# Two attention layers on eight cores: another order of PSUM banks for the output projection's first blocks

## The edit

The banks of the eight output blocks were W0, W1, W2, S0, S1, S2, W0, W1. Now they are the two work banks that do not hold the denominators of head 6, then the bank that does, and the rest as before: W1, W2, W0, S0, S1, S2, W0, W1. VectorE gets two kinds of waits besides: the second piece of a reciprocal of denominators waits for the same semaphore as the first, and the normalization of every head but the last waits until the head's values have all been accumulated.

```diff
 OUT_ITEMS = [(m, n) for m in range(KT) for n in range(HALVES)]
-OUT_BANK = dict(zip(OUT_ITEMS, [W0, W1, W2, S0, S1, S2, W0, W1]))
+DEN_BANK = PLACES["den", LAST - 1, 0]
+OTHER_BANKS = [b for b in WORK_BANKS if b != DEN_BANK]
+OUT_BANK = dict(zip(OUT_ITEMS, OTHER_BANKS + [DEN_BANK] + SCORE_BANKS + [W0, W1]))
 AHEAD = OUT_ITEMS[:5]
...
             def reciprocal(layer, h, piece):
-                if piece == 0:
-
-                    dve.wait_ge(act_drained, upto("act", layer, ("den", h, 0)))
+                dve.wait_ge(act_drained, upto("act", layer, ("den", h, 0)))
                 cols = slice(piece * P, (piece + 1) * P)
                 v.reciprocal(dens[:, cols], dens[:, cols]).then_inc(recips_made, 1)
 
             def normalize(layer, h):
 
+                if h != LAST:
+                    dve.wait_ge(values_used, steps(layer, h, JT - 1))
                 if h == LAST:
                     dve.wait_ge(last_recips, layer + 1)
                 elif h >= SPREAD:
```

## What the kernel has to compute

```python
def layer(x):                       # x: (8, 512, 32, 32)
    h = group_norm(x, gamma, beta)  # 32 groups
    q, k, v = project(h)            # 512 -> 3 * 512, 8 heads of 64
    attn = softmax(q @ k.T / 8)     # 1024 x 1024 per head
    out = attn @ v
    return x + project_out(out) + bias
```

## Baseline

| | before |
|---|---|
| median of 3 runs (lowest to highest) | 526.4 us (525.86 to 526.49) |
| profiled execution, its own time | 525.78 us |
| span of its slowest core, core 0 | 524.1 us |
| TensorE (PE) busy | 515.7 us, 98% |
| VectorE (DVE) busy | 379.5 us, 72% |
| ScalarE (ACT) busy | 299.0 us, 57% |
| GpSimd (POOL) busy | 256.9 us, 49% |
| share of PE in the chain that ended last | 95% |
| share of DVE in that chain | 2% |

### One profiled run, no edit

One profiled execution on the slowest core, in us unless ns is written; L12 is line 12 of the kernel. 1 busy time (PEld: TensorE's weight loads), 2 busy tenths in 40 slices (PEclk: granted clock), 3 DMA queues, 4 the chain that ended last, 5 costly groups with the idle time before them and its releaser, 6 DMA issues.

```text
span 524.1 us, 6507 instructions; the slowest of 8 cores (521.7 to 524.1 us)
## 1 busy us (share of the span) xinstructions
PE 515.7 (98%) x2229; PEld 324.1 (62%) x2229; DVE 379.5 (72%) x583; ACT 299.0 (57%) x551; POOL 256.9 (49%) x144
## 2 busy tenths in 40 slices
PE   7999999999999999998999999999999999999997
PEld 5488666556655655544788875755566556555565
DVE  5768727886787688767782884588678867985963
ACT  2754579348845874671147736764686569546410
POOL 3810472965397548670062009376908790957000
PEclk9999999999999999998999999999999999999999
DMA  8120000100010100070141001010001000004104
GB/s 231 52 81 0 7 35 21 41 12 10 23 40 17 45 20 1 17 243 3 42 147 54 0 1 41 9 53 1 21 13 49 1 21 18 4 1 133 48 1 160
DMA packets 11264, 22.47 MB, mean 43 GB/s; under 512 B 2400, under 2 KB 5472, under 8 KB 11232
## 3 DMA queue, kind: packets, MB, share of 16 engines
q1 hardware_dynamic: 11088, 21.80, 13.2%
q10 hardware_dynamic: 144, 0.26, 0.1%
HBM read 14.71 MB, written 4.19 MB: 36 GB/s over the span
## 4 chain that ended last, share of the span: by engine, by line
PE 95%; DVE 2%; DMA 1%; issue 1%; ACT 0%; POOL 0%; SPq 0%; ACTq 0%; DVEq 0%; POOLq 0%
PE bank L1088 32%; PE bank L1275 22%; PE bank L1157 13%; PE bank L1259 12%; PE bank L1265 11%; PE bank L1119 3%; DMA x_res<-x 1%; PE bank L1174 1%; DVE recips L1040 1%; PE bank L1162 0%; DVE sum_dve L988 0%; PE bank L1182 0%; DVE stats L872 0%; PE bank L1197 0%; ACT probs L787 0%
## 5 line engine op out<-in xcount | busy, mean ns | idle before, releaser
L846 DVE TENSOR_REDUCE mx<-bank 128x1 f32<-128x512 f32 x256 | 161.9, 685 | 34.3 <-PE bank L1157 33.4
L787 ACT ACTIVATE probs<-bank 128x512 f32<-128x512 f32 x160 | 89.2, 600 | 68.9 <-PE bank L1265 64.1
L652 POOL TENSOR_TENSOR sum_pool<-sum_pool,probs 128x1024 f32<-128x1024 f32 x46 | 110.3, 2397 | 3.1
L1259 PE MATMUL bank<-q_hh,k_lh 128*128 128x512 f32 x256 | 105.1, 411 | 0.0
L1265 PE MATMUL bank<-q_lm,k_h 68*128 68x512 f32 x256 | 101.2, 395 | 0.0
L1157 PE MATMUL bank<-k_lh,q_hh 128*128 128x512 f32 x256 | 90.2, 411 | 0.0
L1275 PE MATMUL bank<-probs,v_sb 128*64 128x512 f32 x320 | 76.6, 602 | 0.0
L787 ACT ACTIVATE x_res<-bank 128x512 f32<-128x512 f32 x96 | 54.0, 599 | 35.9 <-PE bank L1265 35.3
L1259 PEld LDWEIGHTS bank<-q_hh,k_lh 128*128 128x128 f32 x256 | 48.4, 189 | 31.5 <-issue 10.6
L1157 PEld LDWEIGHTS bank<-k_lh,q_hh 128*128 128x128 f32 x256 | 46.2, 189 | 29.6 <-issue 9.0
L652 POOL TENSOR_TENSOR sum_pool<-sum_dve,probs 128x1024 f32<-128x1024 f32 x6 | 14.4, 2395 | 100.8 <-ACT probs L787 100.8
(11 more groups left out here) (90 smaller groups left out, 704.1 us busy)
## 6 DMA issues: line engine op xcount, KB each, us to landing
w_stage<-weights SPq DMA_DIRECT2D x15, 512.0 KB, 4.4
y<-x_res SPq DMA_DIRECT2D x16, 256.0 KB, 2.1
x_res<-x SPq DMA_DIRECT2D x7, 512.0 KB, 8.8
recips<-dens SPq DMA_DIRECT2D x96, 32.0 KB, 1.8
x_res<-y SPq DMA_DIRECT2D x4, 512.0 KB, 6.2
sum_pool<-weights SPq DMA_DIRECT2D x1, 512.0 KB, 11.0
x_res<-x ACTq DMA_DIRECT2D x1, 256.0 KB, 5.7
x_res<-x SPq DMA_DIRECT2D x1, 256.0 KB, 5.5
```

The costliest lines, as they stand in the source:

```text
L652: gp.tensor_tensor(sum_pool[:, :], (sum_dve if first else sum_pool)[:, :], probs_of(layer, h, tile)[:, :], ALU.add).then_inc(adds_pool, 1)
L787: sc.activation(probs_of(layer, h, j)[:, half_of(n)], bank[SCORE_BANKS[g % 3]][:, :], ACT.Exp, scale=SCALE).then_inc(exps_done, 1)
L846: v.reduce_max(mx[:, t, n:n + 1], ps[:, :], axis=AX.X).then_inc(dve_drained, 1)
L1259: mm(out, k_lh[s][:, keys], q_hh[s][:, half], start=True, stop=False)
```

## On the chip

Run time stayed within half a per cent, down by 0.39%.

| | before | after |
|---|---|---|
| median on the same chip | 526.44 us | 524.41 us |
| ratio to before, 95% interval | | 0.9961 (0.9948 to 0.9975) |
| profiled execution, its own time | 525.78 us | 524.31 us |
| span of its slowest core | 524.1 us (core 0) | 522.6 us (core 4) |

A forecast was written before the change was run, and what follows sets the result against it. TensorE's queue was taken to set the time where the change acts. Removing 1.41 us of waiting, plus about 1.7 us of lost clock on core 0, gains the slowest core 1.5 to 2.4 us: 526.4 to 524.5 us, range 523.3 to 525.7.

The forecast's parts named there:

- The wait is a matter of the bank and not of the operands: First layer's first output block: bank W0, read by the last pair's reciprocal, holds it back 1.41 us; second layer has no wait.
- The size of the gap: TensorE before the first layer's first output block: the new banks take away 1.41 us of its time.
- The clock behind the gap: After the gap, core 0's granted clock is 0.57 over 4 us, losing about 1.7 us more; core 1 stays at 1.00.
- The sum by core: Whole spans: core 0 from 524.1 to about 521.0 us, core 4 522.9 to 521.5, core 2 524.0 to 522.6.
- which lost its clock elsewhere: Core 2's clock loss was placed outside this gap; its span was to go from 524.0 to about 522.6 us.
- The upper end of the gain, 2.4 us: Slowest core's span: forecast to gain about 1.5 to 2.4 us, with the median of 526.4 us following.
- What comes behind moves along: Last denominators, their reciprocal and the residual adds behind the gap hang on TensorE's order and move with it.
- a seventh block that waits for the third block's residual add: Output blocks: seventh waits for third's add, not first's; short wait plus clock fall gives 527.0 us; slower has chance 0.04.
- The added waits of VectorE: VectorE's new waits should find their semaphores already passed; priced at nothing.

## Looking back

### Why the prediction was right in its result, and where its steps were off

**The main cause.** The first output block of the first layer had to wait for a reciprocal of VectorE because it was put into the PSUM bank that the reciprocal reads, and because VectorE came to that reciprocal 2 us late. TensorE stood idle for 1.41 us, and from the first scores to the last denominators of that layer a core lost 1.7 us (195.2 us before, 193.5 us after), and 3.2 us where its clock fell behind the gap (196.8 us). With the new bank order and the wait put back by hand the ratio to the kernel before was 0.9997 (0.9984 to 1.0010), the 1.42 us of idle time included; with the bank order alone, none of the other edits, it was 0.9969 (0.9957 to 0.9980). The kernel with the whole change stands at 0.9961 (0.9948 to 0.9975), 524.41 us after 526.44 us. The prediction of 524.5 us, by the wait removed and the clock kept, had the right cause, but the step by which it came from the cores to the slowest one failed (below).

**The wait is a matter of the bank and not of the operands.** This step held. In another bank the block's first matmul starts 0.23 us behind the last score matmul, while the reciprocal has 1.5 us still to run, and reads the same operands.

**The size of the gap.** The prediction took the 1.41 us of idle time as the price on each core; that term was too small, and it measured 1.7 us. Idle time is counted from the modelled end of a pipelined matmul. From start to start the gap was 1.80 us (239.12 to 240.92 on core 0 before) where 0.23 us is the pace, so 1.57 us; and the first matmul behind the gap held the next one back by 0.33 us in place of 0.23 us (seen where the wait was put back, 242.76 to 243.09). Together that is 1.67 us.

**The clock behind the gap.** The prediction gave 1.7 us more for a core whose clock falls, from 4 us at 0.57; it measured 1.56 us (196.75 us on core 0 less 195.19 us on core 1). In that gap TensorE was idle, and behind it the granted clock read 0.57 over 4 us on core 0, a stretch with work at 1.2 GHz and at 2.4 GHz; on core 1 the same gap left it at 1.00. The first block's matmuls started up to 0.43 us apart on core 0 and 0.23 us apart on core 1. The Trainium skill, page "TensorE: Matmul & The Clock Gate", section "Part 1: The HAM clock gate", says that the gate knows two levels only and opens by activity; 0.57 as a mean of two levels agrees with that. At this place the clock fell on 2 of 8 cores of the kernel before and on 3 of 8 with the wait put back, and on none of the 24 cores of the three kernels without the gap (the change, the bank order alone, the moved split). That the idle time itself brings the fall is read from these counts; a gap filled with useless matmuls was not tried.

**The sum by core.** This step failed. The prediction took the gap's price off the span of each core and gave cores 0, 2 and 4 521.0, 522.6 and 521.5 us; they took 521.4, 519.9 and 522.6 us. It took the start of each core as its own, and so also that of core 2, "which lost its clock elsewhere". That loss lay in the start: on core 2 of the kernel before, TensorE was busy for 2.00 of the 4 us from 8 to 12 us, and the granted clock of the next 4 us was 0.63, where core 1 had 1.00. Neither the fall nor the late start came again on that core. The first score of core 2 came at 54.41 us before and at 52.22 us after, that of core 4 at 53.03 and then, with no such fall, at 54.42 us. Such a fall between 8 and 20 us stood in 8 of the 40 cores of the five profiles (1 before, none after, 2 with the bank order alone, 2 with the wait put back, 3 with the split moved); their first scores came at 54.0 to 55.8 us, those of the other 32 cores at 52.1 to 54.4 us.

That the slowest span came out at 522.6 us, as in the sum, is therefore luck: the sum had it for core 2, and core 4 had it through a late start. The upper end of the gain, 2.4 us, follows from no term of the sum. The median fell by 2.0 us; the 1.7 us that each core gained are shown, and how the rest divides between the falls behind the gap and the scatter of the start is not. With the bank order alone the median fell by 1.7 us, from 527.54 to 525.86 us. Which core is last is set by the start and by where the clock falls.

**What comes behind moves along.** That the work behind the gap would only shift with it held. From the denominators of the first layer to those of the second it took 252.0 to 252.2 us before and after, and the rest 22.2 to 22.6 us. The prediction's rival, a seventh block that waits for the third block's residual add, did not come: in the timeline after, core 0, that add is done at 258.76 and the seventh block's first matmul starts at 260.64.

```profile
258.06 0.70 DVE L928 SCALAR_TENSOR_TENSOR x_res<-bank,par,x_res 128x512 f32<-128x512 f32 x1
...
260.64 0.40 PE L1090 MATMUL bank<-o_hi,w_hi 128*128 128x512 f32 x1
```

**The added waits of VectorE.** Priced at nothing, and nothing shows: with them the stretch from the first scores to the last denominators took 193.44 to 193.59 us, without them 193.45 to 193.65 us.

**What the prediction did not ask.** It saw that only the first layer had the wait and left it at that. The reason was GpSimd: with the old banks, and only GpSimd's weight split moved from step 3 to step 6 of the last head, VectorE's two subtractions fell from 3.46 to 1.41 us, the reciprocal ended 0.53 us ahead of the block, the wait was gone, and the ratio was 0.9971 (0.9959 to 0.9982). Two different edits remove the same wait, and either leaves nothing of it; their gains should not add up, though both together were not run.

### What to carry to other kernels

When an engine that bounds the kernel waits, ask whether the releaser makes an operand or only frees a buffer: if it frees a buffer, giving the work another free buffer removes the wait, and the timeline has most of its price: the distance from start to start less the usual pace (1.57 of the 1.7 us here), plus what the clock may lose behind the gap (about 1.5 us, on 5 of 16 cores). When the same code waits in one layer and not in another, lay the two stretches side by side on all engines: the difference names the cause (here two instructions that took 3.46 us beside GpSimd and 1.41 us without). Read gains between two fixed marks on each core; the slowest span alone mixes them with the scatter of the start, here 2.3 us, and with falls of the clock that the change does not touch.

### What the runs showed of the hardware that was not expected

VectorE's subtraction of two SBUF operands and GpSimd's subtraction of two SBUF operands don't run side by side: a pair of VectorE's took 3.45 to 3.47 us while GpSimd's pair ran (3.56 to 3.58 us in the kernel before), on every core of the four kernels that had them together, and 1.41 us when GpSimd's was moved away, while single ones of GpSimd's then took 1.29 and 1.48 us on core 0. On core 0 of the kernel before both pairs together ran from 230.96 to 235.08, 4.12 us; one after the other they would take 3.99 us (1.41 and twice 1.29). The reciprocal, which reads PSUM, took 3.36 us beside GpSimd's 1.48 us instruction as it does without it. The Trainium skill, page "SBUF — State Buffer", section "Who interferes with whom", says that a VectorE instruction with two SBUF inputs contends with a GpSimd instruction that reads SBUF, the later one being blocked for the whole of the other, and that one with at most one SBUF input, outside the two-port modes, does not. Both halves agree with these numbers.
